# Idle matrix products in six of the 24 units of a fused attention stage

## The chip, the cores and the metric

One Trainium2 chip; the program runs on all 8 cores, and each core takes 2 of the 16 images. The metric is the device time of the slowest core in microseconds (us). TensorE (PE in the profile) has two clock levels here, 1.2 and 2.4 GHz; the profile gives the granted clock as a share, 0.50 or 1.00, and a value between them for a stretch in which it changed.

## What is computed

The reference chains four blocks on x of 16 x 32 x 32 x 96 in fp32: a focal block, a gated convolution block, a selective scan and a windowed attention block. The change lies in the last one, which for each image is:

```python
y = roll(layernorm(x), (-4, -4)); xw = windows of 8 x 8 tokens
q, k, v = xw @ qkv_w.T + qkv_b                      # 6 heads of 16
attn = softmax(q * scale @ k.T + rel_bias + mask)   # 64 x 64 for each window and head
out = (attn @ v) @ proj_w.T + proj_b
x2 = x + roll(window_reverse(out), (4, 4))
return x2 + gelu(layernorm(x2) @ mlp_w1.T + mlp_b1) @ mlp_w2.T + mlp_b2
```

## The kernel before

`window_block` runs this stage as the last of the kernel, partly in the shadow of the scan. A core's two images are cut into four **items** (numbers 0 to 3) of 512 tokens. `pipeline` walks through **passes**; in a pass one item is in its attention (`at(3)`), the next one has its inputs made (`at(2)`), the one after that is normed (`at(1)`), and the item before is in its projection and MLP (`at(4)`). The loop starts at pass 3, so there are four passes with an attention item and one more, the last, in which only item 3's MLP is left. I call the pass in which item n is in its attention "item n's pass".

A pass has six **units**, t = 0 to 5. Each engine has its own program and walks through the same units in the same order; semaphores tie them together. On TensorE a unit holds, in this order: `scores` of window group t (t below 4; L1847), the input product of the next item (`in_unit`: its turn L1890, q L1899 twice, k L1903, v L1911), `values` of group t - 2 (L1867), one step of the item before (`project` L1919 at t = 0, `turn_out` L1925 at t = 2, `mlp1` L1933 from t = 3), `turn_probs` (L1857) and `turn_heads` (L1875), and last the idle products. `mlp2` (L1939) ends the pass. The last pass has only project, turn_out, mlp1 and mlp2.

On VectorE (DVE) a unit holds `lower` (add the bias L2079, row maximum L2083, subtract L2085), the copies of the inputs (L2102, L2109), the residual add (L2114) and the norms (L134, L138, L141, L154), and `normalise` (L2091, L2095). The norm of the item two passes ahead is scaled (L154) in unit 5, behind `normalise` of group 3. ScalarE does exp, the copies out of PSUM and the gelu.

An **idle product** is one call's worth of `keep_warm` (L195 to L198): identity times identity into the bank that `values` writes, read by nobody. In the profile one idle product is two rows of L198, since an fp32 matmul is issued in two passes; transposes (L1857, L1875, L1890, L1925) are one row each. Before the change each unit of an attention pass has one idle product at its end, and the last pass four in each of its first three units: 36 products, 72 rows.

`WP2` is 4, `ITEMS` 4, `LAST` 3, `MLP_AT` 3.

Of the kernel before, what the change touches and what calls it, by code (L numbers as in the profile page):

```python
# [30 lines left out]
ITEMS, TILES = 2 * B, J // 2  # L31
# [60 lines left out]
def wait_earlier(eng, sem, value):  # L92

    if value > 0:
        eng.wait_ge(sem, value)
# [99 lines left out]
def keep_warm(nc, bank, ident, products):  # L195

    for _ in range(products):
        nc.tensor.matmul(bank[:, 0:P], ident[:, :], ident[:, :], start=True, stop=True)  # L198
# [587 lines left out]
LAST = ITEMS - 1  # L786
# [908 lines left out]
WP2 = NWIN // 4  # L1695
# [68 lines left out]
def window_block(nc, block, ph, d, k, x, win, banks, scan, out_stored):  # L1764
# [9 lines left out]
    probT_ps, value_ps, headsT_ps, out_ps = bank(3), bank(4), bank(5), bank(7)  # L1774
# [11 lines left out]
    PROJECT_AT, TURN_AT, MLP_AT = 0, 2, 3  # L1786
# [5 lines left out]
    def part(m, per, n):  # L1792

        return per * m.n + n + 1

    def pair(m, t):

        return part(m, WP2, t)
# [5 lines left out]
    def window(t, side):  # L1804
        return slice((2 * t + side) * WT, (2 * t + side + 1) * WT)
# [29 lines left out]
    def _(pe):  # L1835
        def scores(m, t):
            u = m.buf(2)
            wait_earlier(pe, biased, pair(m, t - 1))
            if t == 0:
                pe.wait_ge(k_ready, m.made())  # L1840
                pe.wait_ge(q_ready, part(m, 2, 1))
            for r in range(HP):
                rows = slice(32 * r, 32 * r + 32)
                for tile in range(2):
                    for side in range(2):
                        cols = window(t, side)
                        last = nc.tensor.matmul(score_ps[side * WT:(side + 1) * WT, r * HALF + tile * WT:r * HALF + (tile + 1) * WT],  # L1847
                                                q[rows, u, tile, cols], kT[rows, u, cols], start=True, stop=True)
            last.then_inc(scored, 1)

        def turn_probs(m, t):
            pe.wait_ge(exp_done, pair(m, t))
            if m.n == 0 and t == 0:
                pe.wait_ge(v_ready, 1)
            wait_earlier(pe, probT_ready, pair(m, t - 1))
            for r in range(HP):
                last = nc.tensor.transpose(probT_ps[:, r * P:(r + 1) * P], prob[:, t % 2, r * P:(r + 1) * P], k.ident[:, :])  # L1857
            last.then_inc(probs_turned, 1)

        def values(m, t):  # L1860
            pe.wait_ge(probT_ready, pair(m, t))
            wait_earlier(pe, heads_ready, pair(m, t - 1))
            if t == 0:
                pe.wait_ge(v_ready, m.made())
            for side in range(2):
                for r in range(HP):
                    last = nc.tensor.matmul(value_ps[side * WT:(side + 1) * WT, r * 2 * VC:(r + 1) * 2 * VC],  # L1867
                                            probT[:, t % 2, r * P + side * WT:r * P + (side + 1) * WT],
                                            vv[:, m.buf(2), 2 * t + side, r, :], start=True, stop=True)
            last.then_inc(valued, 1)  # L1870

        def turn_heads(m, t):
            pe.wait_ge(heads_ready, pair(m, t))
            wait_earlier(pe, aT_ready, pair(m, t - 1))
            nc.tensor.transpose(headsT_ps[0:C, 0:P], heads[:, t % 2], k.ident[:, :]).then_inc(heads_turned, 1)  # L1875
# [39 lines left out]
        def project(m):  # L1915
            pe.wait_ge(aT_ready, pair(m, WP2 - 1))
            wait_earlier(pe, out_ready, m.n)
            for j in range(TILES):
                last = nc.tensor.matmul(out_ps[:, j * C:(j + 1) * C], aT[:, m.buf(2), j * P:(j + 1) * P], pw[:, :], start=True, stop=True)  # L1919
            last.then_inc(proj_done, 1)  # L1920

        def turn_out(m):
            pe.wait_ge(norm2.normed, m.made())
            for j in range(TILES):
                last = nc.tensor.transpose(out_ps[0:C, j * P:(j + 1) * P], norm2.cen[:, m.buf(2), j, :], k.ident[:, :])  # L1925
            last.then_inc(out_turned, 1)

        def mlp1(m, n):
            if hidden_ps(m, n) is out_ps and n:
                pe.wait_ge(gelu_done, part(m, KH, n - 1))  # L1930
            else:
                pe.wait_ge(mT_ready, m.made())
            nc.tensor.matmul(hidden_ps(m, n)[:, :], w1[:, n * P:(n + 1) * P], mT[:, :], start=True, stop=True).then_inc(m1_done, 1)  # L1933

        def mlp2(m):
            pe.wait_ge(gelu_done, part(m, KH, KH - 1))
            for j in range(TILES):
                for n in range(KH):
                    last = nc.tensor.matmul(out_ps[:, j * C:(j + 1) * C], hid[:, n, j * P:(j + 1) * P], w2[:, n, :], start=(n == 0),  # L1939
                                            stop=(n == KH - 1))  # L1940
            last.then_inc(m2_done, 1)

        def step(at, units=range(STEPS)):
            for t in units:
                for m in at(3):
                    if t < WP2:
                        scores(m, t)
                for m in at(2):
                    in_unit(m, *IN_UNITS[t])
                for m in at(3):  # L1950
                    if t >= 2:
                        values(m, t - 2)
                for m in at(4):
                    if t == PROJECT_AT:
                        project(m)
                    elif t == TURN_AT:
                        turn_out(m)
                    elif t >= MLP_AT:
                        mlp1(m, t - MLP_AT)
                for m in at(3):  # L1960
                    if 1 <= t <= WP2:
                        turn_probs(m, t - 1)
                    if t >= 2:
                        turn_heads(m, t - 2)
                keep_warm(nc, value_ps, k.ident, 1 if at(3) else 6 if at(2) else 4 if t < MLP_AT else 0)
            for m in at(4):
                mlp2(m)

# [10 lines left out]
        in_unit(item(0), "v", 0)  # L1979
        scan.tensor()  # L1980
        pipeline(pe, step, ITEMS, 4, start=3)

    @block.scalar
# [446 lines left out]
```

## Time and profile before

| | us |
|---|---|
| median of 3 runs | 715.69 (714.73 to 717.30) |
| the profiled execution's own time | 714.88 |
| its span, slowest core (core 3) | 713.0 |
| fastest core (core 6) | 699.7 |

| core 3 over the span | PE | DVE | ACT | POOL |
|---|---|---|---|---|
| busy us | 569.2 | 523.4 | 322.0 | 359.5 |
| share | 80% | 73% | 45% | 50% |

Times in the trace are microseconds from the start of the core's span. The attention stage, from the first scores of item 0 on, fills some 113 us of the 713. A PE row's length includes the way through the array, so rows on PE overlap by about a quarter of a microsecond; what counts is where the next one starts. An idle time in brackets stands before the instruction, with what ended it.

### The profile page before, as it was taken

To read this page: it belongs to the slowest core of one execution; us is meant where nothing else is said; L and a number is where in the kernel's file an instruction comes from. 1 tells how busy PE (TensorE), PEld (TensorE's weight loads), DVE (VectorE), ACT (ScalarE), POOL (GpSimd) and SP (SyncE) were. 2 spreads that over 40 slices of the span, in tenths; PEclk is the share of its full clock that TensorE was granted. 3 is DMA by queue.
4 is the path that set the end of the run, shared out by engine and by line. 5 is a ranking of instruction groups with operands and counts; after the bars stand their busy time and mean duration, and the time that the engine had idled before them with its cause. 6 is when DMAs were issued, how large, how long until landed. Compare 5 with 4: busy or idle time off the path is not lost.

```text
span 713.0 us, 10310 instructions; the slowest of 8 cores (699.7 to 713.0 us)
## 1 busy us (share of the span) xinstructions
PE 569.2 (80%) x4028; PEld 303.8 (43%) x4028; DVE 523.4 (73%) x765; ACT 322.0 (45%) x427; POOL 359.5 (50%) x193
## 2 busy tenths in 40 slices
PE   0867527999977887979988977998966988898695
PEld 0456525775746622323332322332421334566564
DVE  3338943443486439999999999999999998776511
ACT  0219500323374263635935832935834815345331
POOL 4013321221100036899999996899998952221001
PEclk9995555999967799989999999999996999879969
DMA  7910055000103038932145892110201100000000
GB/s 154 248 32 18 3 130 140 1 0 1 42 17 75 17 93 209 240 91 81 40 114 144 205 216 54 41 49 31 59 30 29 27 0 2 1 2 12 13 0 23
DMA packets 28561, 47.88 MB, mean 67 GB/s; under 512 B 18185, under 2 KB 19330, under 8 KB 27586
## 3 DMA queue, kind: packets, MB, share of 16 engines
q1 hardware_dynamic: 28514, 47.23, 26.0%
q8 instruction: 32, 0.52, 0.3%
q14 instruction: 15, 0.12, 0.1%
HBM read 42.20 MB, written 5.01 MB: 66 GB/s over the span
## 4 chain that ended last, share of the span: by engine, by line
DVE 29%; issue 19%; PE 14%; ACT 3%; POOL 0%; DVEq 0%; ACTq 0%
DVE s_banks L1579 12%; DVE s_state L1590 10%; PE s_banks L1396 2%; PE s_banks L1358 2%; PE s_banks L1939 2%; PE s_banks L1933 1%; DVE w_bias L1745 1%; DVE w_peak L2083 1%; DVE s_c_rep L2079 1%; PE s_banks L1867 1%; DVE s_c_rep L2085 1%; ACT s_c_rep L2040 1%; DVE w_w_n_part L134 1%; PE s_banks L1847 1%; PE s_banks L1353 1%
## 5 line engine op out<-in xcount | busy, mean ns | idle before, releaser
L1664 POOL TENSOR_TENSOR s_state<-s_state,s_c_rep 128x1024 f32<-128x1024 f32 x95 | 222.8, 2376 | 32.2 <-DVE s_state L1590 31.9
L1396 PE MATMUL s_banks<-s_state,ident 128*128 128x512 f32 x384 | 190.6, 628 | 0.9 <-POOL s_state L1664 0.9
L1590 DVE TENSOR_TENSOR_SCAN s_state<-s_decay,s_banks 128x1024 f32<-128x1024 f32 x75 | 171.5, 2287 | 2.8 <-ACT s_decay L1478 0.3
L1396 PEld LDWEIGHTS s_banks<-s_state,ident 128*128 128x128 f32 x384 | 74.2, 199 | 106.0 <-issue 80.1
L1478 ACT ACTIVATE s_decay<-s_dt,s_a_neg 128x1024 f32<-128x1024 f32 x75 | 85.3, 1144 | 40.9 <-DVE s_state L1590 40.4
L1579 DVE TENSOR_TENSOR s_banks<-s_dx,s_banks 128x1024 f32<-128x1024 f32 x75 | 90.7, 1209 | 7.1 <-PE s_banks L1347 5.0
L1353 PE MATMUL s_banks<-s_rows,s_sel 96*128 96x512 bf16 x138 | 44.4, 405 | 42.0 <-DVE s_state L1590 42.0
L1478 ACT ACTIVATE s_banks<-s_dt,s_a_neg 128x1024 f32<-128x1024 f32 x21 | 23.5, 1119 | 84.6 <-DVE s_state L1590 84.6
L1353 PEld LDWEIGHTS s_banks<-s_rows,s_sel 96*128 96x128 bf16 x138 | 11.8, 101 | 93.8 <-DVE s_state L1590 70.4
L1652 POOL TENSOR_TENSOR s_b_rep<-s_dx,s_b_rep 128x1024 f32<-128x1024 f32 x21 | 49.8, 2372 | 0.0
L1590 DVE TENSOR_TENSOR_SCAN s_state<-s_banks,s_b_rep 128x1024 f32<-128x1024 f32 x21 | 47.6, 2265 | 0.0
L146 POOL TENSOR_TENSOR w_w_n_rstd<-w_w_n_var,minus_half 128x4 f32<-128x4 f32 x12 | 12.2, 1014 | 69.3 <-DVE w_w_n_var L141 69.2
L1637 POOL TENSOR_TENSOR s_left<-s_rest,s_part 128x1024 f32<-128x1024 f32 x2 | 4.3, 2139 | 67.4 <-ACT s_part L1478 67.4
L417 DVE COPY b_lev<-b_gel 32x512 f32<-32x512 f32 x51 | 30.4, 597 | 9.8 <-ACT b_gel L474 9.0
L1543 ACT ACTIVATE scan_y<-s_plain 32x1024 f32<-32x1024 f32 x20 | 30.6, 1531 | 0.4
L254 PE MATMUL b_ps<-b_lev,tw_chunk 96*32 96x64 f32 (+1 forms) x768 | 21.6, 307 | 11.0 <-DVE b_lev L417 6.7
L146 POOL TENSOR_TENSOR c_c_n_rstd<-c_c_n_var,minus_half 128x4 f32<-128x4 f32 x8 | 8.1, 1018 | 42.9 <-DVE c_c_n_var L141 42.9
L254 PEld LDWEIGHTS b_ps<-b_lev,tw_chunk 96*32 96x32 f32 (+1 forms) x768 | 20.0, 170 | 12.4 <-issue 7.7
L1358 PE MATMUL s_banks<-scan_xT,ident 96*32 96x512 f32 x96 | 25.0, 826 | 0.0
L1358 PE MATMUL s_banks<-scan_xT,scan_wc 96*32 96x512 f32 x96 | 23.2, 827 | 2.0 <-PEq L868 2.0
L2114 DVE TENSOR_TENSOR xw<-xw,s_banks 128x384 f32<-128x384 f32 x8 | 4.4, 552 | 22.7 <-PE s_banks L1939 20.3
L417 ACT COPY b_lev<-b_gel 32x512 f32<-32x512 f32 x33 | 20.7, 627 | 0.5
(248 smaller groups left out, 949.8 us busy)
## 6 DMA issues: line engine op xcount, KB each, us to landing
s_c_rep<-scratch_rows SPq DMA_DIRECT2D x120, 128.0 KB, 4.4
s_b_rep<-scratch_rows SPq DMA_DIRECT2D x84, 128.0 KB, 2.8
tw_chunk<-in_tw SPq DMA_DIRECT2D x5, 1152.0 KB, 18.0
tw_chunk<-in_tw SPq DMA_DIRECT2D x2, 1536.0 KB, 27.1
scratch_parts<-s_part SPq DMA_DIRECT2D x2, 768.0 KB, 4.1
scratch_rows<-s_rest SPq DMA_DIRECT2D x2, 512.0 KB, 3.1
x<-in_x SPq DMA_DIRECT2D x2, 384.0 KB, 4.0
scratch_mix<-b_acc SPq DMA_DIRECT2D x3, 256.0 KB, 2.7
```

Source lines behind the costliest of these rows:

```text
L146: self.nc.gpsimd.tensor_tensor(self.rstd[:, u], self.var[:, u], self.minus_half[:, 0:self.tiles], ALU.pow).then_inc(self.rstdd, 1)
L254: last = nc.tensor.matmul(out[c * H:(c + 1) * H, g * B * W:(g + 1) * B * W], tile[:, ch, :], src[0:rows, ch, :, n * step:n * step + W], st ...
L417: last = copy(*spread_copy(lev[level + 1], gel[level], bank, c, s, FOCAL[level + 1][0] // 2))
L1353: return nc.tensor.matmul(out, sel[:, n % GROUP, :], rows[:, m, g, half(h)], start=True, stop=True)
L1358: last = nc.tensor.matmul(out[quadrant(o), :], weights(o), scan_half(xT[:, m], o, h), start=True, stop=True)
L1396: last = nc.tensor.matmul(ysum[:, half(h)], k.ident[:, :], state[:, t % RING, half(h)], start=(n == 0), stop=(n == NS - 1))
L1478: return nc.scalar.activation(dst, src, *a, **kw)
L1543: nc.scalar.activation(y[quadrant(o), v % DB, :].rearrange("p (r w) -> p r w", w=W), scan_view(sc.plain[quadrant(o), 0], o), ACT.Copy).the ...
L1579: nc.vector.tensor_tensor(inputs[t % 2][:, :], dx[:, u % 2, :], inputs[t % 2][:, :], ALU.mult).then_inc(multiplied, 1)
L1590: nc.vector.tensor_tensor_scan(state[:, t % RING, :], factor, term, 0.0, ALU.mult, ALU.add).then_inc(scanned, 1)
L1652: nc.gpsimd.tensor_tensor(product, dx[:, t // NS % 2, :], product, ALU.mult).then_inc(pool_multiplied, 1)
L1664: nc.gpsimd.tensor_tensor(state[:, t % RING, :], state[:, t % RING, :], c_rep[:, n, :], ALU.mult).then_inc(weighted, 1)
```

## The change

It adds a predicate `thin`, true in six units: item 0's units 4 and 5, item 1's unit 0, item 3's units 0, 1 and 2. In these, three idle products are issued behind the scores (in item 0's two units, which have no scores, first thing in the unit), and the one at the end becomes three. It also drops the branch that gave six products when no item is in its attention but one has its inputs made; with the loop starting at pass 3 that never occurs. So 5 products are added in each of six units, 30 in all, or 60 rows; nothing else moves.

```diff
+        def thin(at, t):
+
+            n = at(3)[0].n if at(3) else ITEMS
+            return n == 0 and t >= WP2 or n == 1 and t == 0 or n == LAST and t < MLP_AT
+
         def step(at, units=range(STEPS)):
             for t in units:
                 for m in at(3):
                     if t < WP2:
                         scores(m, t)
+                if thin(at, t):
+                    keep_warm(nc, value_ps, k.ident, 3)
                 for m in at(2):
                     in_unit(m, *IN_UNITS[t])
                 for m in at(3):
@@
-                keep_warm(nc, value_ps, k.ident, 1 if at(3) else 6 if at(2) else 4 if t < MLP_AT else 0)
+                if thin(at, t):
+                    keep_warm(nc, value_ps, k.ident, 3)
+                else:
+                    keep_warm(nc, value_ps, k.ident, 1 if at(3) else 4 if t < MLP_AT else 0)
```

## Rows read from the trace of the kernel before

**Rows 1.** View by core: the slowest one's span and mean granted clock.
```profile
core 3: 713.0 us, clock 0.887
```

**Rows 2.** Stretches of core 3: busy (instructions) of PE, PEld, DVE, ACT, POOL; granted clock; DMA.
```profile
616.00:618.00 2.00, 1.00 (x28) 0.71 (x27) 1.30 (x7) 0.39 (x3) 1.02 (x1) 0.89 0.00 0
618.00:620.00 2.00, 1.68 (x8) 1.65 (x9) 1.84 (x5) 0.55 (x2) 0.00 (x0) 0.50 0.03 8
...
630.00:632.00 2.00, 2.00 (x31) 1.50 (x30) 0.21 (x1) 1.68 (x4) 0.79 (x1) 0.69 0.00 0
...
672.00:674.00 2.00, 0.51 (x24) 0.37 (x24) 1.90 (x9) 0.00 (x0) 1.02 (x1) 1.00 0.00 0
674.00:676.00 2.00, 0.69 (x12) 0.57 (x12) 1.93 (x6) 0.90 (x2) 0.00 (x0) 0.90 0.03 8
...
688.00:690.00 2.00, 2.00 (x18) 1.67 (x17) 0.20 (x1) 1.05 (x3) 0.00 (x0) 0.69 0.00 0
```

**Rows 3.** Timeline of core 3, PE: start, length, line, tiles, count, idle before.
```profile
615.35 0.68 PE L1867 MATMUL s_banks<-s_c_rep,w_probT 128*64 128x34 f32 x12
...
616.76 0.39 PE L198 MATMUL s_banks<-ident 128*128 128x128 f32 x2
...
619.21 1.86 PE L1919 MATMUL s_banks<-s_c_rep 97*128 97x96 f32 x8
...
696.24 1.98 PE L198 MATMUL s_banks<-ident 128*128 128x128 f32 x16
```

**Rows 4.** Timeline of core 3, DVE, around the end of item 0's pass.
```profile
613.18 1.13 DVE L2109 COPY s_c_rep<-s_banks 64x384 f32<-64x384 f32 x2 [0.75 <-PE s_banks L1911]
...
617.22 1.05 DVE L154 TENSOR_SCALAR s_plain<-xw,w_w_n_moments,w_w_n_rstd 128x96 f32<-128x96 f32 x4 [0.66 <-POOL w_w_n_rstd L146]
...
621.11 0.55 DVE L2114 TENSOR_TENSOR xw<-xw,s_banks 128x384 f32<-128x384 f32 x1 [1.19 <-PE s_banks L1919]
```

**Rows 5.** Stretch of core 3 behind that add, columns as in rows 2.
```profile
621.10:628.70 7.60, 7.60 (x71) 4.16 (x70) 7.19 (x29) 2.41 (x5) 1.01 (x1) 0.50 0.00 0
```

**Rows 6.** Timeline of core 3, PE turn_out L1925 and DVE lower behind it, item 1 and item 2.
```profile
628.82 1.09 PE L1925 MATMUL s_banks<-ident,s_c_rep 128*96 128x128 f32 x4
...
631.79 0.56 DVE L2079 TENSOR_TENSOR s_c_rep<-s_banks,w_bias 128x384 f32<-128x384 f32 x1 [2.37 <-PE s_banks L1847]
...
653.35 0.64 PE L1925 MATMUL s_banks<-ident,s_c_rep 128*96 128x128 f32 x4 [1.04 <-DVE s_c_rep L154]
...
655.21 0.56 DVE L2079 TENSOR_TENSOR s_c_rep<-s_banks,w_bias 128x384 f32<-128x384 f32 x1 [1.52 <-ACT s_xs L1989]
...
665.35 2.92 PE L1939 MATMUL s_banks<-s_c_rep 128*128 128x96 f32 x24 [0.44 <-ACT s_c_rep L2040]
```

**Rows 7.** Core 1, same units: two stretches, then PE and DVE timeline.
```profile
624.00:626.00 2.00, 0.69 (x11) 0.57 (x8) 1.88 (x7) 0.41 (x1) 0.37 (x1) 0.88 0.00 0
...
628.00:630.00 2.00, 2.00 (x32) 1.10 (x33) 1.15 (x3) 0.46 (x2) 0.00 (x0) 0.77 0.00 0
...
625.61 1.09 PE L1925 MATMUL s_banks<-ident,s_c_rep 128*96 128x128 f32 x4 [1.31 <-DVE s_c_rep L154]
...
628.78 0.56 DVE L2079 TENSOR_TENSOR s_c_rep<-s_banks,w_bias 128x384 f32<-128x384 f32 x1 [2.83 <-PE s_banks L1847]
```

**Rows 8.** Timeline of core 3 in item 3's pass, PE and DVE.
```profile
669.07 1.10 PE L1919 MATMUL s_banks<-s_c_rep 97*128 97x96 f32 x8 [0.38 <-DVE xw L2114]
...
670.49 0.55 DVE L2114 TENSOR_TENSOR xw<-xw,s_banks 128x384 f32<-128x384 f32 x1
...
676.73 1.09 PE L1925 MATMUL s_banks<-ident,s_c_rep 128*96 128x128 f32 x4 [0.98 <-DVE s_c_rep L154]
...
679.90 0.56 DVE L2079 TENSOR_TENSOR s_c_rep<-s_banks,w_bias 128x384 f32<-128x384 f32 x1 [2.83 <-PE s_banks L1847]
...
691.57 2.92 PE L1939 MATMUL s_banks<-s_c_rep 128*128 128x96 f32 x24 [0.44 <-ACT s_c_rep L2040]
```

**Rows 9.** Chain of waits: one idle product at the lower clock.
```profile
630.77 0.43 PE s_banks L198 x2
```

## The prediction, made before the changed kernel was run

> **What bounds the kernel now.** I read the cores first [rows 1]: core 3 sets the end, and all eight show the same two dips of the clock in the attention stage, so a change of some us on core 3 is a change of the metric if the others follow. Then I read core 3 in stretches of 2 us [rows 2]. The reader is to see two places where the clock falls to the lower level (1.2 GHz) and what PE did just before. The first fall is late in 616 to 618, after PE was busy for only 1.00 of 2 us; it comes back in 630 to 632. The second is in 674 to 676, after 0.51 and 0.69 of 2 us; it comes back in 688 to 690. Each time some 13 us run at half the clock. The program's code says which units are the thin ones: the end of item 0's pass with the first unit of item 1's, and units 0 to 2 of item 3's. These are the six units that the change fills.
>
> Then the timelines and the chain of waits say who is late there. In unit 4 of item 0's pass DVE waits for the v product on PE [rows 4], then for the norm's power on POOL [rows 4], and in item 1's unit 0 for project on PE [rows 4]. From there to the turn_out DVE is busy 7.19 of 7.60 us while PE, at half clock, is busy throughout [rows 5]: two engines run nearly level, so what the faster clock can give is only what DVE leaves.
>
> **What is added, and its price.** At full clock one idle product, two rows, is 0.39 us long with the way through the array, and eight in a run, 16 rows, are 1.98 [rows 3]: (1.98 - 0.39) / 14 = 0.113 us a row, so 0.22 us a product (I use 0.22; 3 make 0.67). At half clock the chain has 0.43 us for one [rows 9]. Thirty more products are 6.7 us of PE at full clock. What of it is on the path depends on the unit.
>
> **Item 0's units 4 and 5, item 1's unit 0.** In unit 4 three products stand ahead of the v product, for whose end DVE waits: 3 x 0.22 = +0.67 us for all of DVE behind it [rows 4], with the norm of item 2 and its power on POOL. In unit 5, `values` of group 3 started at 615.35 and took 0.68 [rows 3]; it is now behind 0.67 + 2 x 0.22 + 3 x 0.22, so at 617.13, and ends at 617.8. DVE's `normalise` of that group stands ahead of the norm's scale in DVE's order, and takes some 0.45 us; so the scale, which began at 617.22 [rows 4], begins near 618.25: +1.0 us, ends at 619.3. PE meanwhile issues three products at the end of unit 5, the scores (0.45 us) and three more, and is free at 620.2, so the turn of item 2 waits for PE and no longer for the norm. It then needs 0.45 us and project 0.9 us at full clock, where project's start at 619.21 and a length of 1.86 us [rows 3] led to an add at 621.11. With 0.17 us until the result is seen that is an add at 621.8: +0.7 us [rows 4]. So all that the full clock gives in turn and project (about 1.4 us) is spent, and 0.7 us more. Queued behind the added products there are in_unit, project, values, turn_probs and turn_heads; ACT's copies wait for these but are not late, since ACT is busy 2.41 of 7.60 us [rows 5]. No DMA is issued by PE, and SP and POOL have nothing that is moved.
>
> Behind the add DVE has 7.19 us of work in 7.60 us [rows 5], at either clock. So the norm's scale ahead of turn_out also comes 0.6 to 0.7 us later, and turn_out starts at 629.4 and not at 628.82 [rows 6]. From turn_out to the next `lower` it took 631.79 - 628.82 = 2.97 us with the low clock and takes 655.21 - 653.35 = 1.86 us in item 2's pass at full clock [rows 6]. That gives 631.3 (0.5 us earlier than before) if the clock is full there, and 632.4 (0.6 later) if it is low.
>
> **Does the clock hold there?** Only in part, I think. Core 1 shows the same units with the clock back at full between its two low parts: in 624 to 626 PE was busy 0.69 of 2 us, waiting for the norm ahead of turn_out, and the clock fell; it came back in 628 to 630 [rows 7]. On core 1 too turn_out to `lower` took 628.78 - 625.61 = 3.17 us [rows 7]. With the change PE waits longer there than the 1.04 us of item 2's pass [rows 6], since DVE has item 3's first norm step to do besides; I estimate 2.5 us. And unit 2 of item 1's pass gets no added product. So I take the clock to fall there once more, late, and to rise at about the same moment as before; low for part of turn_out to `lower` I take +0.3 us, between -0.5 and +0.6.
>
> **Item 3's units 0 to 2.** Here DVE is the late one, and the additions cost nearly nothing at full clock. Unit 0: three products ahead of project move it from 669.07 to 669.3; it ends at 670.4, and DVE takes it up at 670.49 without a wait [rows 8]. Unit 1: turn_probs moves back by four products, 0.9 us, but ACT takes its result only behind the exp of group 1, which waits for DVE, and DVE is busy 1.90 of the 2 us from 672 to 674 and 1.93 of the next 2 [rows 2]. Unit 2: `scores` of group 2 wait for DVE's `lower` of group 1 in any case, and `values` for ACT. DVE's work is the cover in all three units; if it were gone, up to five products, 1.1 us a unit, would show, 3.3 us in all. In the stretch from 672 to 676 PE's work rises from 0.51 + 0.69 = 1.20 us [rows 2] by 6 x 0.22 to about 2.5 us: three products of unit 1, three behind the scores of unit 2. I take the clock to hold on that.
>
> What it is worth: turn_out to `lower` is 679.90 - 676.73 = 3.17 us [rows 8] against 1.86 at full clock [rows 6], a gain of 1.31, less two products at the end of unit 2 (2 x 0.22 = 0.45): 0.86 us. From this `lower` to mlp2 it is 691.57 - 679.90 = 11.67 us [rows 8] against 665.35 - 655.21 = 10.14 us in item 2's pass, which has the same chain of ACT and mlp1, and more products [rows 6]: 1.53 us. Together -2.4 us. The last pass is unchanged.
>
> **The sum.** +0.3 - 2.4 = -2.1 us. The profiled execution, 714.88 us of which 713.0 is the span, would go to 712.8. The median shown, 715.69, is 0.8 above it, and would go to 713.6; I say 713.5. A measurement of this kernel can tell about 0.3% (2.1 us) from no change, so this sits on that bound.
>
> **Rivals.**
> 1. *The clock holds throughout item 1's pass too.* Then -0.5 - 2.4 = -2.9 us: 712.8. For it: item 2's pass holds with one product a unit, where the wait ahead of turn_out is 1.04 us [rows 6]. Against it: the wait here is 2.5 us, and core 1 [rows 7].
> 2. *The second fall is only put off.* After turn_out in unit 2 PE's work is seven transposes, one more, and three products; if the clock falls behind it, the 0.86 us are kept, the 1.53 us are lost: 715.69 + 0.3 - 0.9 = 715.1. For it: PE's work to the turn is thin in time. Against it: on core 3 the clock came back in 630 to 632 and on core 1 in 628 to 630 right behind eight transposes, scores and one product [rows 2, 7].
> 3. *Slower: the second fall stays.* The place is PE's waits between 672 and 676.7: if the three products of unit 1 lie too far ahead of the stretch that matters, only three more and `values` are left in the waits up to turn_out. Then the two further products at the end of unit 2 stand on the path at 0.43 us [rows 9]: +0.86, with +0.3 to +0.6 from item 1's pass: 716.9 to 717.2. It decides where the clock's record shows 0.50 at turn_out of item 3. For it: where the fall comes differs among cores (in 614 to 618 on core 3 [rows 2], and low, full and low again on core 1 [rows 7]), so the added work must suit every core.
> 4. *It does not hold the clock at all*: idle products do not count as work. Then item 1's turn, scores and project are late by up to 2 us and two products at half clock come to it, +2.5 to 3: with item 3's +0.9 some 719. Against it: in the last pass eight products [rows 3] fill a stretch that stays at full clock.
>
> A rule of the Trainium skill speaks for rival 2: TensorE: Matmul & The Clock Gate, "Part 4: PE-mode transpose", says that transposes are not counted as busy in the same way and do not bring the full clock. By it the sum would be that of rival 2, 715.1. Rows 7 speak against it, as far as rows that are mixed with scores can.
>
> **Chances.** My forecast 0.45 (712.9 to 714.3); rival 1 0.12; rival 2 0.15; rival 3 0.22; rival 4 0.06. The forecast lies below the bound of 0.3% (713.54) in some six parts of ten, 0.27, and rival 1 wholly: faster 0.39. Rival 4 and a bad end of rival 3 are above 717.8: slower 0.09. The rest, 0.52, is the same within 0.3%. The range leaves out rival 4 and the tails of the others: 712.4 to 717.3.
>
> **What would show it.** L198 has 132 rows. In the stretches of core 3 the granted clock is 1.00 in 616 to 626; the add behind item 1's project comes about 0.7 us later than 621.11; turn_out follows the norm and not PE. If the clock is full at 630, rival 1 is right; if it is 0.50 there, my step. In item 3's pass L2114 of project is at an unchanged distance from the pass's start, the clock is 1.00 from unit 2 to mlp2, and turn_out to mlp2 takes 12.4 us and not 14.84. A low clock from turn_out on is rival 3, from unit 3 on rival 2. The forecast is wrong if DVE, in item 1's pass, turns out to have room behind the add, or if a fall comes up in item 2's pass, which the shift of the work by some tenths of a us could bring.

## The result and the profile after

| | before | after |
|---|---|---|
| median | 716.05 us (4 runs, 714.73 to 717.30) | 723.01 us (4 runs, 721.14 to 728.56) |
| the profiled execution | 714.88, span 713.0 (core 3) | 723.89, span 722.0 (core 7) |

The ratio is 1.0112, with a 95% interval of 1.0068 to 1.0156: slower by about 8 us by that ratio (the medians differ by 7.0), where 713.5 and a range up to 717.3 were forecast. The prediction was wrong in its sign and in its range.

The page of the changed kernel: its head, the busy times, the granted clock in 40 slices.
```profile
span 722.0 us, 10430 instructions; the slowest of 8 cores (707.8 to 722.0 us)
...
PE 573.2 (79%) x4088; PEld 308.7 (43%) x4088; DVE 526.5 (73%) x765; ACT 322.3 (45%) x427; POOL 359.4 (50%) x193
...
PEclk9987757999977798999989998999988996999969
```
PE is busy 4.0 us longer than before, DVE 3.1 us, and the span is 9.0 us longer. So more than half of it isn't work but waiting, and the view by core says where to look:
```profile
core 3: 713.2 us, clock 0.890
...
core 7: 722.0 us, clock 0.889
```
The mean clock is no lower than the 0.887 of [rows 1]. The cores no longer do the same thing. Before, the attention stage took 112.8 to 113.2 us on every core, with 27.3 us of it at the lower clock; now it takes 117.2 to 122.5. The stages start at different times on each core in each run, so from here on I count from a core's first `scores` of item 0.

Stretches of the kernel before, core 3: item 0's pass, item 1's, and item 3's with the last (item 2's takes 23.4 us before and after, at 1.00 both times). Columns as in [rows 2].
```profile
600.10:617.10 17.00, 13.29 (x218) 9.06 (x216) 13.61 (x47) 7.80 (x22) 3.94 (x4) 1.00 0.00 1
617.10:644.70 27.60, 25.64 (x257) 18.26 (x256) 18.13 (x67) 11.37 (x30) 6.08 (x7) 0.75 0.01 2
...
668.20:713.00 44.80, 31.19 (x281) 23.79 (x280) 15.29 (x51) 11.38 (x25) 4.02 (x4) 0.85 0.05 14
```
The same three stretches of the changed kernel, core 3, and behind them some of 2 us.
```profile
593.70:612.90 19.20, 15.49 (x237) 11.29 (x236) 14.56 (x51) 8.06 (x23) 4.04 (x4) 1.00 0.01 2
612.90:640.50 27.60, 24.05 (x270) 17.13 (x269) 17.26 (x63) 11.19 (x27) 6.00 (x6) 0.88 0.01 1
...
663.90:713.20 49.30, 37.09 (x311) 29.75 (x310) 15.29 (x51) 11.31 (x25) 4.03 (x4) 0.83 0.05 13
...
620.00:622.00 2.00, 0.68 (x12) 0.57 (x12) 1.90 (x8) 0.68 (x2) 0.00 (x0) 1.00 0.00 0
622.00:624.00 2.00, 0.90 (x8) 0.90 (x9) 1.41 (x7) 0.22 (x1) 0.87 (x1) 1.00 0.00 0
624.00:626.00 2.00, 2.00 (x30) 0.97 (x28) 1.00 (x2) 1.51 (x4) 1.10 (x2) 0.70 0.00 0
...
672.00:674.00 2.00, 1.57 (x8) 1.55 (x9) 0.73 (x4) 0.55 (x1) 1.00 (x1) 0.65 0.00 0
...
678.00:680.00 2.00, 0.70 (x5) 0.35 (x3) 0.43 (x3) 1.87 (x3) 0.00 (x0) 1.00 0.03 8
680.00:682.00 2.00, 0.95 (x13) 0.86 (x14) 0.20 (x1) 1.27 (x5) 0.00 (x0) 1.00 0.00 0
682.00:684.00 2.00, 1.98 (x9) 1.19 (x7) 0.26 (x1) 1.17 (x3) 0.00 (x0) 0.71 0.00 0
...
702.00:704.00 2.00, 2.00 (x4) 0.78 (x3) 0.00 (x0) 0.56 (x1) 0.00 (x0) 0.67 0.00 0
```
The reader is to see that the clock no longer falls at the end of item 0's pass (1.00 in its stretch, and up to 624), and that it now falls in four other places: in 624 to 626, behind two stretches with PE busy 0.68 and 0.90; in 672 to 674; in 682 to 684, behind 0.70 and 0.95; and in the last pass. On core 3 the lower clock adds up to 23.9 us, on core 0 to the very 27.3 of before (and core 0 takes 120.1 us for the stage). The time at the lower clock was moved, and little of it removed.

The eight cores show four patterns (us; "low" is the stage's time at the lower clock, the next four columns are the lengths of the passes):

| cores | low | item 0's | item 1's | item 2's | item 3's and the last | stage |
|---|---|---|---|---|---|---|
| all, before | 27.3 | 16.9 | 27.7 | 23.4 | 44.8 (45.1 on two) | 112.8 to 113.2 |
| 3 and 4 | 23.9 | 19.2 | 27.6 | 23.4 | 49.2 to 49.3 | 119.3 to 119.4 |
| 0 and 2 | 27.3 | 19.2 | 28.6 | 23.4 | 48.9 to 49.0 | 120.1 to 120.2 |
| 1 and 7 | 34.1 | 23.7 | 26.3 | 23.4 | 49.0 | 122.5 |
| 5 and 6 | 21.1 | 19.2 | 31.0 | 24.7 | 42.4 | 117.2 to 117.4 |

The stretches of core 6, items 1, 2 and 3 with the last:
```profile
609.80:640.70 30.90, 27.75 (x267) 20.10 (x266) 17.18 (x63) 11.25 (x27) 6.00 (x6) 0.72 0.01 1
640.70:665.50 24.80, 21.68 (x261) 15.65 (x260) 13.10 (x38) 13.74 (x29) 2.00 (x2) 0.93 0.04 10
665.50:707.80 42.30, 29.51 (x311) 23.54 (x310) 15.30 (x51) 11.31 (x25) 4.03 (x4) 0.99 0.06 15
```
Every core pays 2.2 us in item 0's pass. Cores 0, 2, 3 and 4 lose another 4.2 to 4.4 us in item 3's pass and the last. Cores 5 and 6 win 2.4 us there, but lose 3.3 us in item 1's pass, where the clock is low from 27.9 to 45.0 us behind the first scores, and 1.3 us in item 2's, where it falls once more. Cores 1 and 7 come below.

PE's timeline of the changed kernel, core 3: one or two rows where each new piece begins.
```profile
593.72 0.50 PE L1847 MATMUL s_banks<-s_dt,s_c_rep 32*64 32x64 f32 x24
...
623.10 0.64 PE L1925 MATMUL s_banks<-ident,s_c_rep 128*96 128x128 f32 x4 [2.26 <-DVE s_c_rep L154]
...
637.62 2.92 PE L1939 MATMUL s_banks<-s_c_rep 128*128 128x96 f32 x24 [0.44 <-ACT s_c_rep L2050]
...
672.43 0.98 PE L1925 MATMUL s_banks<-ident,s_c_rep 128*96 128x128 f32 x4 [0.99 <-DVE s_c_rep L154]
...
681.05 0.68 PE L1867 MATMUL s_banks<-s_c_rep,w_probT 128*64 128x34 f32 x12 [2.00 <-ACT w_probT L2005]
...
687.83 5.40 PE L1939 MATMUL s_banks<-s_c_rep 128*128 128x96 f32 x24
694.03 1.10 PE L1919 MATMUL s_banks<-s_c_rep 97*128 97x96 f32 x8 [0.81 <-DVE xw L2124]
...
699.35 0.64 PE L1925 MATMUL s_banks<-ident,s_c_rep 128*96 128x128 f32 x4 [2.40 <-DVE s_c_rep L154]
...
705.91 2.92 PE L1939 MATMUL s_banks<-s_c_rep 128*128 128x96 f32 x24 [0.78 <-ACT s_c_rep L2050]
```
And DVE's, same core (L2089 is `lower`, L2119 the copy of the v product, L2124 the add).
```profile
611.83 1.04 DVE L154 TENSOR_SCALAR s_plain<-xw,w_w_n_moments,w_w_n_rstd 128x96 f32<-128x96 f32 x4
...
615.60 0.55 DVE L2124 TENSOR_TENSOR xw<-xw,s_banks 128x384 f32<-128x384 f32 x1 [0.34 <-PE s_banks L1919]
...
624.96 0.56 DVE L2089 TENSOR_TENSOR s_c_rep<-s_banks,w_bias 128x384 f32<-128x384 f32 x1 [1.52 <-ACT s_xs L1999]
...
632.47 1.12 DVE L2119 COPY s_c_rep<-s_banks 64x384 f32<-64x384 f32 x2 [3.17 <-PE s_banks L1911]
...
676.33 0.56 DVE L2089 TENSOR_TENSOR s_c_rep<-s_banks,w_bias 128x384 f32<-128x384 f32 x1 [3.56 <-PE s_banks L1847]
...
693.33 0.55 DVE L2124 TENSOR_TENSOR xw<-xw,s_banks 128x384 f32<-128x384 f32 x1 [7.76 <-PE s_banks L1939]
```
The timeline of the kernel before, PE, core 3: the first scores, mlp2 of item 1's pass, and the last pass.
```profile
600.15 0.50 PE L1847 MATMUL s_banks<-s_dt,s_c_rep 32*64 32x64 f32 x24
...
641.92 2.92 PE L1939 MATMUL s_banks<-s_c_rep 128*128 128x96 f32 x24 [0.44 <-ACT s_c_rep L2040]
...
695.30 1.10 PE L1919 MATMUL s_banks<-s_c_rep 97*128 97x96 f32 x8 [0.81 <-DVE xw L2114]
...
700.62 0.64 PE L1925 MATMUL s_banks<-ident,s_c_rep 128*96 128x128 f32 x4 [2.41 <-DVE s_c_rep L154]
...
705.74 2.92 PE L1939 MATMUL s_banks<-s_c_rep 128*128 128x96 f32 x24 [0.78 <-ACT s_c_rep L2040]
```
Each landmark against before, on core 3 (us from the first scores at 600.15 and 593.72):

| landmark | before | after | difference |
|---|---|---|---|
| scale behind the last `normalise` of item 0 [rows 4] | 17.1 | 18.1 | +1.0 |
| add behind item 1's project [rows 4] | 21.0 | 21.9 | +0.9 |
| turn_out in item 1's pass [rows 6] | 28.7 | 29.4 | +0.7 |
| `lower` behind it [rows 6] | 31.6 | 31.2 | -0.4 |
| end of item 1's pass | 44.6 | 46.8 | +2.1 |

| item 3's and the last pass, length | before | after | difference |
|---|---|---|---|
| first scores to turn_out | 8.53 | 8.53 | 0.0 |
| turn_out to `lower` [rows 8] | 3.17 | 3.90 | +0.7 |
| `lower` to mlp2 [rows 8] | 11.67 | 11.50 | -0.2 |
| mlp2 to the last pass's project | 3.73 | 6.20 | +2.5 |
| that project to its turn_out | 5.32 | 5.32 | 0.0 |
| turn_out to the last mlp2 | 5.12 | 6.56 | +1.4 |

The two tables give +2.1 and +4.4, and the stage is 6.5 us longer on this core: 119.4 us. mlp2 took 5.40 us at the lower clock where it had taken 2.92 [rows 8], and DVE's next add, at 693.33, waited 7.76 us for its end.

The slowest core, 7, has one thing more. Two stretches of 2 us of the changed kernel on core 7, whose first scores are at 599.5:
```profile
601.00:603.00 2.00, 1.07 (x26) 0.59 (x26) 1.90 (x4) 1.78 (x5) 0.00 (x0) 0.96 0.00 0
603.00:605.00 2.00, 2.00 (x7) 1.21 (x5) 1.76 (x10) 0.90 (x2) 0.10 (x1) 0.50 0.04 8
```
Here the clock falls 3.4 us after the first scores, in item 0's unit 1, long before any unit that the change touches; it stays low to 17.0, and item 0's pass takes 23.74 us instead of 19.18. That is 4.6 us. The whole stage takes 122.5 us there against the 112.9 of the slowest core before: +9.6, less some 0.6 for an earlier start, is the 9.0 of the spans. Cores 1 and 7 do it, the other six don't.

### The profile page after: what moved, and what is told of

Read it like the earlier page. It is cut to its first block, busy times and chain, and to the rows that moved or that the text cites. A ratio compares the mean times of both kernels' runs of the same rounds, so it can differ in the third digit from the quotient of the medians.

```text
span 722.0 us, 10430 instructions; the slowest of 8 cores (707.8 to 722.0 us)
## 1 busy us (share of the span) xinstructions
PE 573.2 (79%) x4088; PEld 308.7 (43%) x4088; DVE 526.5 (73%) x765; ACT 322.3 (45%) x427; POOL 359.4 (50%) x193
## 4 chain that ended last, share of the span: by engine, by line
DVE 27%; issue 19%; PE 16%; ACT 3%; POOL 0%; DVEq 0%; ACTq 0%
DVE s_banks L1579 11%; DVE s_state L1590 9%; PE s_banks L1396 2%; PE s_banks L1358 2%; PE s_banks L1939 2%; PE s_banks L198 2%; PE s_banks L1933 2%; PE s_banks L1867 1%; PE s_banks L1347 1%; DVE w_bias L1745 1%; PE s_banks L1847 1%; ACT s_c_rep L2050 1%; PE s_banks L1857 1%; PE s_banks L1353 1%; DVE w_w_n_part L134 1%
## 5 line engine op out<-in xcount | busy, mean ns | idle before, releaser
L1353 PE MATMUL s_banks<-s_rows,s_sel 96*128 96x512 bf16 x138 | 44.7, 407 | 45.2 <-DVE s_state L1590 45.1
L1478 ACT ACTIVATE s_banks<-s_dt,s_a_neg 128x1024 f32<-128x1024 f32 x21 | 23.5, 1121 | 91.9 <-DVE s_state L1590 91.8
L254 PE MATMUL b_ps<-b_lev,tw_chunk 96*32 96x64 f32 (+1 forms) x768 | 18.1, 265 | 11.5 <-DVE b_lev L417 5.2
L2124 DVE TENSOR_TENSOR xw<-xw,s_banks 128x384 f32<-128x384 f32 x8 | 4.4, 553 | 26.7 <-PE s_banks L1939 25.0
L198 PE MATMUL s_banks<-ident 128*128 128x128 f32 x132 | 23.1, 307 | 0.0
L254 PEld LDWEIGHTS b_ps<-b_lev,tw_chunk 96*32 96x32 f32 (+1 forms) x768 | 16.4, 140 | 13.1 <-issue 9.2
```

Of the source, the lines that this page charges most:

```text
L254: last = nc.tensor.matmul(out[c * H:(c + 1) * H, g * B * W:(g + 1) * B * W], tile[:, ch, :], src[0:rows, ch, :, n * step:n * step + W], st ...
L1353: return nc.tensor.matmul(out, sel[:, n % GROUP, :], rows[:, m, g, half(h)], start=True, stop=True)
L1478: return nc.scalar.activation(dst, src, *a, **kw)
```

## The experiments

Three theories. **M**, the low clock is moved: added products carry the clock over the units that they fill, and it falls at the next wait of PE, where PE's work is on the path. **P**, price: the idle products themselves, standing on the path, cost the time. **C**, chance: the two executions differ in what comes before the stage. Unless I say otherwise a stage time is that of one core in the profiled execution, and a ratio is to the kernel before, run on the same chip.

**The kernel before once more.** No edit.

> The kernel before once more, for a second trace of it. Theory M (the low clock is moved by the products): both low parts lie where they lay, from about 17.4 to 31 us and 75.4 to 89 us behind the first scores on most cores, and the stage from there to the end takes 112.8 to 113.2 us. Theory C (where the clock falls is chance from one execution to the next, and the slower time is an unlucky phase): some cores show the low parts elsewhere, and stage lengths that differ by several us. Time 716 by either.

0.9987 (0.9946 to 1.0028). Seven cores have the low stretches of before (six of them two, one the three that cores 1 and 7 had) and 112.8 to 113.3 us. Core 2 has 114.0. On it the clock falls again at 28.4 us and stays low to 38.6, item 1's pass ends 2.7 us later than on core 0, and the second low stretch is half as long (76.1 to 83.0), which gives 1.5 us back: a later place costs more than the old one with no product added. No core falls in item 0's pass. So C explains 1 us on one core, not 4 to 10 us on eight.

**Half of the change each.** Items 0 and 1 alone, and item 3 alone:
```diff
 first_three
-            return n == 0 and t >= WP2 or n == 1 and t == 0 or n == LAST and t < MLP_AT
+            return n == 0 and t >= WP2 or n == 1 and t == 0
 last_three
+            return n == LAST and t < MLP_AT
```


> Only item 0's units 4 and 5 and item 1's unit 0 are filled; item 3's units have one product again. Theory M: the clock holds at item 1's unit 0 and falls at the wait ahead of its turn_out; item 1's pass ends about 3 us later than before, as in the full change, and item 3's pass is as before, with its low part from turn_out on: 719. Theory P (the products cost their own PE time wherever they stand): 15 of the 30 products, half of the 7 us: 719.5, with no part of it behind the first scores of item 2's pass. The two differ in where the low part of item 1's pass lies: M wants it some 10 us later than before.

> Only item 3's units 0 to 2 are filled. Theory M: item 1's pass as before; in item 3's pass the clock holds to unit 3 and falls at the wait for ACT ahead of values in unit 4, low over two mlp1, mlp2 (5.3 us and not 2.9) and again in the last pass: the stage is 3 to 4.5 us longer, 719 to 720. Theory P: 15 products of 0.22 us of which most lie in waits of DVE: at most +1, 717. My forecast of before the run: 713.3 (the clock is full to the end).

1.0049 (1.0010 to 1.0087) and 1.0053 (1.0013 to 1.0093): each half alone makes the kernel slower, both only just clear of the noise. With the first half five cores take 113.4 us, and three take 116.0, 116.7 and 120.7. The five have only 14.1 us at the lower clock, half of what they had, and their stage is still 0.6 us longer than before: 2.24 us went into item 0's pass, and of the 13 us that run at the full clock again, the passes show 0.1 us in item 1's (27.57) and 1.5 in item 3's with the last (43.25 instead of 44.8). Core 7 falls at 76.1 and stays low for 23.9 us, over mlp2: 49.41 us. I had expected the low part of item 3's pass from turn_out on at its old length; it is half as long on seven cores. With the last half item 0's pass is 16.94 again on seven cores, and the clock, held through item 3's units 0 to 2, falls at 99 us on six cores, behind the wait ahead of turn_out in the last pass; on two of them it is back after 3.4 us (43.97 us for the pass and the last, stage 112.0), on the other four it stays low for 10 us or to the end (46.9 to 47.5, stages of 115.0 to 115.6). The remaining two are the longest: core 3 (119.0) falls at 79.5 and again at 103.4, and core 5 (122.6) has the early fall that core 7 showed with the change. The wait ahead of `values` in unit 4, where I had expected the fall, let it come on core 5 alone. So the same products win or lose by where the next fall lies, and that differs among cores with the same program.

**The same products, a quarter of the rows.** Behind the scores three products of 32 rows of the identity, at the end one full one and two of 32 rows:
```diff
-                    keep_warm(nc, value_ps, k.ident, 3)
+                    keep_warm(nc, value_ps, k.ident[0:32], 3)
@@
-                    keep_warm(nc, value_ps, k.ident, 3)
+                    keep_warm(nc, value_ps, k.ident, 1)
+                    keep_warm(nc, value_ps, k.ident[0:32], 2)
```


> The change with all added products of 32 rows of the identity and not 128: the same columns and the same time on PE, a quarter of the array at work. They write the same bank that nobody reads. Theory M, with activity counted by the array's rows at work: these do not hold the clock, both low parts are where they were before, and the added products stand on the path at the low clock: +2.5 to +4 us, 719 to 720. Theory P: as the change, 723. If products count by time alone, the record of the clock is that of the change, 723.

1.0222 (1.0167 to 1.0278). The stretches of this kernel on core 1, whose first scores are at 590.5:
```profile
602.00:604.00 2.00, 2.00 (x37) 1.76 (x36) 0.77 (x4) 0.39 (x3) 1.08 (x2) 1.00 0.00 0
604.00:606.00 2.00, 1.82 (x27) 1.35 (x23) 1.54 (x5) 0.14 (x1) 0.93 (x1) 0.62 0.03 8
```
PE is busy 2.00 and 1.82 of 2 us, and the clock falls at 14.0 us, in the middle of the filled units, 3.4 us earlier than in the kernel before; it stays low to 37.9. Three more cores do the same; on the other four it falls at 17.6 to 18.1, where it fell before. The stage is 120.6 to 126.9 us, so my 719 to 720 was too low: the first low part ends at 37.8 to 38.5 and not at 31. The products stand in the same order, take PE the same time at one clock (a median of 275 ns a row in both kernels) and hold nothing. That is the price without the gain: a busy PE was not enough here, and in the changed kernel it was the full rows of the added products that held the clock in units 4 and 5.

**The change once more**, no edit, on the chip of the next runs.

> The change once more, for a second trace of it. Theory M: the stage from the first scores on takes 117 to 122.5 us on the eight cores, against 112.8 to 114 before; cores on which item 3's pass and the last one stay at full clock take 42.4 us for them, the others about 49, before 44.8. Theory C: cores spread between 113 and 122 without such a rule.

1.0128 (1.0072 to 1.0185, from two runs), stages from 117.2 to 122.2. Core 2 is one like core 6 of the first run (42.37 us for item 3's and the last pass), core 0 one with the early fall, at 3.1 us, which costs 1.4 us there. Cores 4 and 5 show a pattern that the first run hadn't (30.9 us for item 1's pass and 48.3 for item 3's and the last). The spread among the cores is part of the change.

**More products, but in the waits.** The change as it is, and 28 products where PE waited in the trace after: in front of turn_out in item 1's pass, ahead of `values` in unit 4 of item 3's, and in the last pass. Those ahead of turn_out wait for the add (long over by then), so that the bank they write is free. FILL gives the products for each item's pass (4 is the last), unit and place. The places are A behind the scores, B behind `in_unit`, C behind `values`, D behind the step of the item before, E behind turn_probs, F behind turn_heads. The diff is cut.
```diff
+        FILL = {(1, 2, 'C'): 8, (3, 4, 'B'): 8, (4, 0, 'A'): 3, (4, 2, 'C'): 9}
+        def idle(at, t, place):
+            ...
+            if place == "C" and count:
+                for m in at(4):
+                    pe.wait_ge(x1_done, m.made())
+            keep_warm(nc, out_ps if place in "CE" else value_ps, k.ident, count)
```


> The change, with idle products added in the waits behind which its clock fell: eight ahead of turn_out in item 1's pass (into the bank that project has used, behind a wait for an add that is long done), eight ahead of values in unit 4 of item 3's pass, and three and nine in the last pass ahead of project and turn_out. Theory M: the clock holds from item 1's pass to the end on most cores, the stage takes about 2.2 (item 0) + 26 (item 1) and the rest as in the best cores: 110 to 112 us, so 714 to 715, faster than before by up to 2 us. Theory P: 28 more products make it slower again, by up to 6 us: 729.

0.9965 (0.9931 to 0.9999), just clear of no change. Six cores take 110.0 to 110.1 us, with 0.5 us at the lower clock. Two stretches of this kernel, core 3, item 1's pass and item 3's with the last:
```profile
606.90:632.00 25.10, 23.17 (x289) 17.47 (x290) 16.98 (x63) 11.11 (x27) 6.00 (x6) 1.00 0.01 2
...
655.40:697.80 42.40, 34.00 (x351) 27.99 (x350) 15.28 (x51) 11.31 (x25) 4.02 (x4) 1.00 0.06 15
```
28 products more than the change, and the stage is 7 us shorter than on the best core with it: P can't be the main cause. Item 1's pass is 25.1 and not 27.6, item 3's and the last 42.4 and not 49.3; what remains is item 0's 2.24 us. Core 2 falls once more, at 76.1 us, and takes 111.5; core 0 has the early fall (3.2 us) and takes 114.6.

**Waits only.** None of the products of the change; instead 79 in the waits of all passes, and the same with 32 rows each.
```diff
-            return n == 0 and t >= WP2 or n == 1 and t == 0 or n == LAST and t < MLP_AT
+            return False
+        FILL = {(0, 1, 'A'): 3, (0, 2, 'E'): 1, (0, 3, 'E'): 3, (0, 4, 'E'): 3, (0, 5, 'E'): 2, (1, 0, 'A'): 3, (1, 2, 'B'): 1, (1, 2, 'C'): 8, (1, 4, 'B'): 1, (1, 5, 'B'): 2, (1, 5, 'F'): 1, (2, 1, 'D'): 3, (2, 2, 'C'): 4, (2, 4, 'B'): 1, (2, 5, 'B'): 2, (2, 5, 'F'): 1, (3, 0, 'A'): 1, (3, 1, 'D'): 1, (3, 1, 'F'): 3, (3, 2, 'B'): 5, (3, 2, 'C'): 4, (3, 4, 'B'): 8, (3, 5, 'B'): 2, (3, 5, 'F'): 1, (4, 0, 'A'): 3, (4, 2, 'C'): 9, (4, 5, 'F'): 3}
 fill32
-            keep_warm(nc, out_ps if place in "CE" else value_ps, k.ident, count)
+            keep_warm(nc, out_ps if place in "CE" else value_ps, k.ident[0:32], count)
```


> None of the change's products; instead 79 products put only into PE's waits, as the trace of before shows them, in every pass of the stage, each wait filled to less than its length. Theory M: no price (the waits hold them), and the clock holds: items' passes of 16.9, 25 to 26, 23.4 us and 42.4 to the end, 108 to 110 us in place of 112.8: 712 to 713. Theory P: 79 x 0.22 us more of PE, 17 us, are hardly hidden: over 720.

> The same 79 products at the same places, but of 32 rows of the identity: the same time on PE, little of the array at work. Theory M: the clock falls where it falls before, and since it is then low, the fillings no longer fit the waits (0.43 us each): slower than before, by 3 us or more. If 32 rows count as much as 128: as fill.

The first: 709.92 us against 715.12, ratio 0.9918 (0.9891 to 0.9945), better than both kernels. The stage is 107.6 us on all eight cores. Its stretches by pass on core 7, the slowest:
```profile
600.40:617.30 16.90, 16.19 (x239) 11.99 (x238) 13.55 (x47) 7.77 (x21) 3.92 (x4) 1.00 0.01 2
617.30:642.50 25.20, 24.13 (x289) 18.35 (x288) 17.90 (x67) 11.41 (x30) 6.13 (x7) 1.00 0.01 2
642.50:666.00 23.50, 23.02 (x279) 17.09 (x278) 13.10 (x38) 13.76 (x29) 2.00 (x2) 1.00 0.04 11
666.00:708.00 42.00, 35.48 (x361) 29.53 (x360) 15.29 (x51) 11.32 (x25) 4.03 (x4) 0.99 0.06 15
```
PE's timeline of the same kernel and core, at the two waits that let the clock fall in the changed kernel:
```profile
625.28 2.05 PE L198 MATMUL s_banks<-ident 128*128 128x128 f32 x16
627.61 0.64 PE L1925 MATMUL s_banks<-ident,s_c_rep 128*96 128x128 f32 x4 [0.28 <-DVE s_c_rep L154]
...
678.87 2.17 PE L198 MATMUL s_banks<-ident 128*128 128x128 f32 x18
681.15 0.68 PE L1867 MATMUL s_banks<-s_c_rep,w_probT 128*64 128x34 f32 x12
```
The 2.26 us ahead of turn_out have become 0.28, the 2.00 us ahead of `values` are gone, and turn_out starts 27.2 us after the first scores (29.4 with the change). Item 0's pass is 16.9 us, and item 2's, at full clock in both kernels, 23.5 and not 23.4: products laid where PE waits cost next to nothing. With 32 rows each the profiled execution took 719.74 us, with full rows 709.77; its stage is 110.6 to 124.1 us and item 3's and the last pass take 56.8 us on four cores, with the clock low from 75.3 to 109.4. The same instructions, the same cover, a quarter of the rows, and the gain is gone.

**The price by itself.** Three products ahead of item 0's unit 4 and nothing else; and the change without the three behind the scores, in all six units (two more at the end of each).
```diff
 ahead_of_v
+        FILL = {(0, 4, 'A'): 3}
 ends_only
-                if thin(at, t):
-                    keep_warm(nc, value_ps, k.ident, 3)
                 for m in at(2):
```


> Only three of the 30 products: those first in unit 4 of item 0's pass, ahead of the v product. By the first term of the forecast they are wholly on the path: item 0's pass 16.94 + 0.67 = 17.6 us. Theory M: the clock still falls at the end of item 0's pass (three products stand too early for it), and the rest is as before: stage 113.5, +0.7 us. If the price is hidden: pass 16.94.

> The change without the three products behind the scores; the six units keep three at their ends. Theory M and the terms of the path: item 0's pass is 19.18 less the 0.67 of unit 4 and the 0.67 of unit 5: 17.9 us, so 1 us of the change's 2.24 is the ends'. The clock: held at the end of item 0's pass, and then falling later as in the change; stage 115 to 119. If the ends cost nothing: pass 16.94.

The first: 1.0001 (0.9960 to 1.0043), stages of 113.1 to 113.5 us. PE's timeline of it, core 4: the first scores of item 0 and of item 1.
```profile
596.36 0.50 PE L1847 MATMUL s_banks<-s_dt,s_c_rep 32*64 32x64 f32 x24
...
613.97 0.50 PE L1847 MATMUL s_banks<-s_dt,s_c_rep 32*64 32x64 f32 x24
```
17.61 us against 16.94: +0.67, as forecast for three. Core 6 has 17.62. On the other six the clock falls at 17.3 to 17.5 us, now inside the pass, which takes 17.65 to 17.86; their stages are 113.1 to 113.3, up to 0.5 us more than 112.8, so the later units take back part of the price. Core 4 falls at 18.1, behind the pass, and core 6 only at 27.8: 17.3 us in all are low there, and the stage is 113.4 us all the same. The second: 1.0101 (1.0043 to 1.0159); item 0's pass is 17.84, +0.90 for four products, and the change's 19.18 is +2.24 for ten. That is 0.224 us a product, all of them on the path. But ends_only is as slow as the change (by the ratios to before) with 18 products fewer, and its stage is 116.3 to 124.1 us, where I had expected at most 119. The price is lower, and the lower clock adds up to 20.5 to 48.1 us, against 21.0 to 34.1 with the change.

**Fewer fillings.** The waits at which the clock had fallen in one of the runs, 48 products:
```diff
+        FILL = {(0, 3, 'E'): 3, (0, 4, 'E'): 3, (0, 5, 'E'): 2, (1, 0, 'A'): 3, (1, 2, 'C'): 8, (3, 1, 'F'): 3, (3, 2, 'B'): 5, (3, 2, 'C'): 4, (3, 4, 'B'): 8, (4, 2, 'C'): 9}
```


> 48 of the 79 products of the kernel that fills the waits: those ahead of turn_heads in item 0's units 3 to 5, ahead of item 1's turn and turn_out, in units 1, 2 and 4 of item 3's pass, and nine in the last pass. Theory M: only the waits at which the clock fell in one of the runs need a filling; stage 107.6 to 108.5 on nearly all cores, time as with 79, 0.992 of before. If the other fillings are needed too, some cores show a low part in item 2's pass or mlp1, and take 2 to 5 us more.

0.9831 (0.9766 to 0.9897), from three runs; its median is 709.6 us, that of the full filling 709.9, on another chip, so I don't rank the two. Seven cores take 107.4 to 107.5 us. The waits of item 2's pass are no longer filled, and on core 0 the clock falls there for 3.4 us; it takes 108.8.

## Why the prediction was wrong, point by point

- **What I read before**: that all eight cores show the same two dips was not so. Cores 1 and 7 had three low parts (18.2 to 25.0, 28.4 to 31.8 and 72.8 to 89.8 us behind the first scores), and the lower clock came to 27.3 us on every core: a first sign that where it falls can change while its sum doesn't.
- **The price** held: 0.22 us a product (0.224), +0.67 for the three ahead of v, +1.0 at the scale, turn_out in item 1's pass +0.7. The add came 0.9 and not 0.7 later. P is true as a term of 2.24 us at the end of item 0's pass, not as the cause: 28 further products took 7 us or more away (after_plus).
- **Item 1's pass, the step that failed first**: "I take the clock to fall there once more, late, and to rise at about the same moment as before". The fall came, behind a wait of 2.26 us (I had estimated 2.5). But it began later and so ended later: low from 31.1 to 37.9 us on core 3, from 28.2 to 38.4 on core 0, to 45.0 on cores 5 and 6; before, it had risen at 31.0. I had priced only the way to the next `lower`, and my bounds are nearly right there: -0.4 at the full clock on core 3 (forecast -0.5), and on core 0, at the low one, `lower` came at 32.6 and not at 31.6, +1.0 (forecast +0.6). What I left out is the low clock behind `lower`: k, v and mlp1 on PE with DVE waiting for them. On core 3 DVE waited 3.17 us for the v product, and `lower` to mlp2 took 637.62 - 624.96 = 12.66 us; before it was 641.92 - 631.79 [rows 6] = 10.13. In the old place the low clock ran in units in which DVE was busy 7.19 of 7.60 us [rows 5] and cost little; in the new one DVE doesn't cover it. This costs 2.5 us on core 3. On cores 5 and 6 item 1's pass is 3.3 us longer than before.
- **Item 3's pass, the step that failed most**: "the clock is 1.00 from unit 2 to mlp2". The term was right where the condition held. PE's timeline of the changed kernel on core 6, turn_out and mlp2 of item 3's pass:
```profile
674.00 0.64 PE L1925 MATMUL s_banks<-ident,s_c_rep 128*96 128x128 f32 x4 [0.99 <-DVE s_c_rep L154]
...
686.44 2.92 PE L1939 MATMUL s_banks<-s_c_rep 128*128 128x96 f32 x24 [0.44 <-ACT s_c_rep L2050]
```

12.44 us from turn_out to mlp2 (forecast 12.4, before 14.84), and 42.4 us for the pass and the last against 44.8: the -2.4 of the sum, on cores 5 and 6. (That isn't the forecast coming true: these two had lost 6.8 us by then, 2.2 at the price, 3.3 in item 1's pass and 1.3 by a fall in item 2's, the one that the prediction named as a sign against itself.) On the other six a clock that was still full met a wait that I hadn't looked at, PE's 2.00 us for ACT ahead of `values` in unit 4, and the one after it, 2.40 us ahead of turn_out in the last pass. On cores 3 and 4 it fell at turn_out already, as in rival 3, with 3.90 us to `lower`, 0.7 more than before (rival 3 said 0.86); it came back and fell again in unit 4. The low stretch then lay over mlp2. Before, the clock had risen again in 688 to 690 [rows 2], ahead of mlp2 at 691.57 [rows 8]: those 13 us at the low clock ran while DVE and ACT were late in any case, and so had cost 2.4 us in 13. I had priced the fall, not the time of its return. "The last pass is unchanged" failed too: from its turn_out to the last mlp2 it took 1.4 us more on core 3.
- **The rivals.** Rival 1 is right only where the waits are filled as well (after_plus, fill). Rival 2 had the mechanism, a fall put off, but let it cost no more than the 1.53 us that it would not gain, where the later places cost 4.4 us on core 3. Rivals 3 and 4 had the sign. Rival 3's place came true on two cores, with 0.7 us of the loss. Rival 4's 719 is the nearest number, by luck: its mechanism is refuted for full products and true for those of 32 rows. None had the later place as its own cost.
- **The rule for transposes** (the Trainium skill, TensorE: Matmul & The Clock Gate, "Part 4: PE-mode transpose"), by which transposes don't count as busy in the same way, was behind rival 2. On core 6 the clock was at 1.00 through turn_out and what follows, on core 3 it fell in the stretch in which turn_out begins, with a wait of 0.99 us ahead on both. No run here tells transposes from that wait.
- **The early fall** on cores 1 and 7 was no step of mine and no rival. It costs 4.6 us there (1.4 to 5.9 in the other runs that have it) and sets the slowest core. It is on one or two cores in the profiled executions of the change, its repetition, last_three and after_plus, and on none of the 16 of the kernel before and its repetition. In the change it comes ahead of every added product, and last_three has nothing added in items 0 and 1 at all, so the products aren't its cause. The change is slower without it too: the other six cores take 117.2 to 120.2 us for the stage. What sets it stays open.

What remains open besides: why cores with one program fall at different places. I can say where each fell and what it cost, not forecast which core does which.

## What to carry to other kernels

Idle products pay where the engine waits, not where it works: laid in the waits they cost next to nothing and gave 5.2 us of the stage (fill), laid ahead of work that others wait for they cost 0.22 us each. A clock that is held over one thin place can fall at the next (it did on every core here), so fill the waits from there to the end of the stage at which it falls in any run (48 products did for seven of eight cores, fill_less), or leave it, and ask for each later place what the low clock would cost there, which is least where another engine is late anyway. When a fall is moved, price both its ends, and compare all cores, as this program behaved in four ways on eight of them.

## What the runs showed of the hardware

Less time at the lower clock isn't less time: 14.1 us instead of 27.3 came with a stage that is 0.6 us longer (first_three, with 2.24 us for the products in it), and 27.3 with one that is 7.3 us longer (core 0 after the change). Products of 32 rows by 128 columns keep PE as busy as those of 128 rows and did not hold the clock: it fell in 604 to 606 us, with PE busy 1.82 of 2 us there and 2.00 of 2 just before (rows32). In the waits, 79 products of 128 rows held it on all eight cores up to the last 1.5 us of the stage, and 79 of 32 rows left it low for 7.1 to 38.5 us (fill, fill32). So PE's busy share did not tell whether the clock would hold; the rows of the operands had to be read with it.
